# Rows for the second cross attention prepared two stages early, the last cross attention as one flow, causal masks by bf16 products

### What does this kernel compute?

```python
x = x + _L0_xattn_ref(_layernorm(x), ctx_1024, ...)     # differential attention
x = x + _L0_attn_ref(_layernorm(x), ...)                # self attention, 16 heads, rope
x = x + _L0_ffn_ref(_layernorm(x), ...)                 # 4 experts, top 2
x = x + _L1_xattn_ref(ctx_1024, _layernorm(x), mask)    # the second cross attention
x = x + _L1_attn_ref(_layernorm(x), ...)                # diagonal recurrence
x = x + _L1_ffn_ref(_layernorm(x), ...)                 # 8 experts, top 2
x = x + _L2_xattn_ref(_layernorm(x), ctx_1024, ...)
x = x + _L2_attn_ref(_layernorm(x), ...)                # causal self attention
x = x + _L2_ffn_ref(_layernorm(x), ...)                 # 8 experts, top 2
x = x + _L3_xattn_ref(_layernorm(x), ctx_1024, mask)    # the last cross attention
x = x + _L3_attn_ref(_layernorm(x), ...)                # causal, 32 largest scores of a row
x = x + _L3_ffn_ref(_layernorm(x), ...)
```

```python
x = layer_norm(x, ln_x_w, ln_x_b); latents = layer_norm(latents, ln_l_w, ln_l_b)
q = latents @ Wq
k, v = jnp.split(jnp.concatenate([x, latents], axis=1) @ Wkv, 2, axis=-1)   # 8 heads of 64
q = l2norm(q) * q_scale; k = l2norm(k) * k_scale
sim = jnp.where(full_mask, einsum(q, k) * 8, max_neg); out = softmax(sim) @ v
return layer_norm(out @ Wo, ln_o_w, ln_o_b)
```

### What does the change do?

1. `RowsAhead`: statistics, norm and transposes of batch 0's context rows for `cross1` are made in the self attention (norm) and the expert stage (transposes, and the statistics of batch 1) before it. `cross1` begins with the key steps of batch 0; the state's and latents' norms and the queries stand between the steps.
2. `cross3` is called once: queries of both halves are folded together, one pipeline of 32 units, one output product. Masks of batches 2 and 3 are spread inside units 4 and 6.
3. Both causal self attentions round identity and mask to bf16 on ScalarE and multiply those. In the last self attention the low half's shift stands after the first round of maxima instead of ahead of it, and the low half's division one round later.

```diff
+class RowsAhead:
+    def on_vector(self, dve, link, b):
+        M = self.M
+        for j in range(NT):
+            ins = dve.bn_stats(self.bn[:, 6 * j:6 * j + 6], M.ctxN[b][:, j, :])
+        link(ins)
+        for j in range(NT):
+            ins = dve.bn_aggr(self.stats[b][:, 2 * j:2 * j + 2], self.bn[:, 6 * j:6 * j + 6])
+        link(ins)
+        dve.tensor_scalar(self.devs[b], self.stats[b].rearrange("p (j k) -> p k j", k=2)[:, 1, :], EPS, None,
+                          ALU.add).then_inc(self.var.sem, 1)
...
+    def norm_on_scalar(self, act, tiles):
+        act.wait_ge(self.shifted.sem, self.shifted.at(1))
+        for j in tiles:
+            act.activation(self.rows[:, j, :], self.M.ctxN[0][:, j, :], ACT.Identity, bias=self.shifts[0][:, j:j + 1],
+                           scale=self.devs[0][:, j:j + 1])
+
+    def on_tensor(self, pe):
+        for bank, js in zip(self.banks, self.chunks):
+            for i, j in enumerate(js):
+                m = KV_TILES[j][1]
+                mm = pe.transpose(bank[:, P * i:P * i + m], self.rows[0:m, j, :], self.M.w("ident")[0:m, 0:m])
+            mm.then_inc(self.turned.sem, 1)
+
+    def on_scalar(self, act, chunks):
+        for c in chunks:
+            n = sum(KV_TILES[j][1] for j in self.chunks[c])
+            act.wait_ge(self.turned.sem, self.turned.at(c + 1))
+            act.activation(self.turned_rows[:, 512 * c:512 * c + n], self.banks[c][:, 0:n], ACT.Identity,
+                           bias=self.M.w("x1_ctx_b_col"), scale=self.M.w("x1_ctx_w_col")).then_inc(self.normed.sem, 1)
...
 def cross1 (TensorE, then VectorE)
                 if n >= 4:
                     pe.wait_ge(kn_made.sem, kn_made.at(n - 3 if n < NK else n - 1))
-                if j < NK - 1:
+                if n < NK - 1:
+                    lhs = ahead.turned_rows[:, n * P:n * P + m]
+                elif j < NK - 1:
                     pe.wait_ge(moved.sem, moved.at(at_turn[("x", n)] + 1))
...
-            row_stats(0, range(NT))
+            key_step(0)
             dve.wait_ge(norm.rstd.sem, norm.rstd.at(1))
...
-            row_sums(0)
+            key_step(1)
             dve.wait_ge(rstd.sem, rstd.at(1))
-            row_shift(0)
...
+            key_step(2)
+            dve.wait_ge(normed.sem, normed.at(2))
+            for b in range(3):
+                latent_rows(b)
+            key_step(3)
             for a in both_qb:
                 ins = dve.memset(a, 0.0)
             link(ins)
...
-            for n in range(NK + 2):
+            for n in range(4, NK + 2):
                 key_step(n)
+                if n in (6, 7):
+                    measure_queries(n - 6)
+                if n in (8, 9):
+                    scale_queries(n - 8)
+                if n in (13, 14):
+                    form_queries(n - 13)
                 beside_keys(n)
...
 def fold_queries
-            for h in range(heads):
-                mm = pe.matmul(M.psS[:, h * N:(h + 1) * N], weights[:, h * P:(h + 1) * P],
-                               M.xnT[:, ks[0] * P:ks[0] * P + N], start=True, stop=True)
-            mm.then_inc(done.sem, 1)
+            for k in BOTH:
+                for i, g in enumerate(groups):
+                    for h in range(g, min(g + 4, heads)):
+                        mm = pe.matmul(banks[k][i][:, (h - g) * P:(h - g + 1) * P], weights[:, h * P:(h + 1) * P], M.XNT(k),
+                                       start=True, stop=True)
+                    mm.then_inc(done.sem, 1)
...
 def cross3
+    def beside(dve, u):
+
+        if u in (4, 6):
+            dve.wait_ge(loaded[1].sem, loaded[1].at(64))
+            spread_mask(dve, 2 + (u - 4) // 2)
+        if u % 8 == 0:
+            dve.wait_ge(spread.sem, spread.at(2 * (u // 8 + 1)))
...
-    attend(nc, M, units=16, parts=lambda u: [(slice(0, P), qp[:, u * P:(u + 1) * P], u // 8)],
+    attend(nc, M, units=32, parts=lambda u: [(slice(0, P), qp[u // 16][:, (u % 16) * P:(u % 16 + 1) * P], u // 8)],
...
 def self_attention
+                ones, mask = mask_operands(M, SA_MASK)
+                pe.wait_ge(rounded.sem, rounded.at(2))
                 for g in range(4):
-                    pe.matmul(ps[:, 8 * g:8 * (g + 1), :], M.w("ident"),
-                              M.w("causal").unsqueeze(1).broadcast_to((P, 8, T)), start=True, stop=False,
-                              skip_group_check=True)
+                    pe.matmul(ps[:, 8 * g:8 * (g + 1), :], ones, mask.unsqueeze(1).broadcast_to((P, 8, T)), start=True,
+                              stop=False, skip_group_check=True)
...
 def self_attention_top
-            dve.wait_ge(scored.sem, scored.at(2))
-            of = mxL.rearrange("p (g x) -> p g x", g=2)
-            link(dve.tensor_reduce(of, psL, AX.X, ALU.max))
-            dve.tensor_tensor(flat(eL), psL, of.unsqueeze(3).broadcast_to((P, 2, 8, HALF)),
-                              ALU.subtract).then_inc(shifted_low.sem, 1)
...
-                    if k == 0 and turn == 2:
+                    if k == 0 and turn == 0:
+                        shift_low()
+                    if k == 0 and turn == 3:
                         divide_low()
```

More of the change, by code:

```diff
@@ L234, with attend @@
 BOTH = (0, 1)
-def attend(nc, M, *, units, parts, keys, values, bufs, pt, consume, bias=None, keep=None, scale=1.0, first=None, load=None):
+def attend(nc, M, *, units, parts, keys, values, bufs, pt, consume, bias=None, keep=None, scale=1.0, first=None, load=None, beside=None):
     tiles = CTX_TILES
@@ L358, in _ @@
                     weight(u - 1)
+                if beside is not None and u < units:
+                    beside(dve, u)
                 if u < units:
@@ L817, in cross0, with __init__, shift_on_vector, on_gpsimd @@
         stacked[i].passed(48 * len(range(i, NU, 3)))
+WIDE = S + T
+NK = len(KV_TILES)
+NB = 4
+R1_KT1, R1_SQ, R1_PAIR, R1_STATS = 0, 4 * WIDE, 4 * WIDE + 1024, 4 * WIDE + 1024 + 3 * P
+R2_ROWS, R2_KN, R2_QB, R2_LATT = 0, 3 * NK * P, 3 * NK * P + 1536, 3 * NK * P + 1536 + 1024
+assert R1_STATS + 2 * 4 * NT <= AWAY and R2_LATT + 2 * P <= AWAY
+class RowsAhead:
+    def __init__(self, M):
+        self.M = M
+        self.var, self.rstd, self.shifted, self.normed, self.turned = (
+            M.count("x1_" + n) for n in ("ctx_var", "ctx_rstd", "ctx_shift", "rows_ahead", "turned_ahead"))
+        self.rows = M.away(1, R2_ROWS, NK * P).rearrange("p (j d) -> p j d", d=P)
+        self.turned_rows = M.away(0, R1_KT1, NT * P)
+        self.bn = M.away(1, R2_KN, 6 * NT)
+        of = [M.away(0, R1_STATS + 4 * NT * b, 4 * NT) for b in range(2)]
+        self.stats, self.devs, self.shifts = [a[:, 0:2 * NT] for a in of], [a[:, 2 * NT:3 * NT] for a in of], \
+            [a[:, 3 * NT:] for a in of]
+        self.banks = [M.psD, M.psC, M.psB, M.psS[:, 1536:2048]]
+        self.chunks = [range(0, 4), range(4, 8), range(8, 12), range(12, 13)]
+    def on_vector(self, dve, link, b):
[8 more added lines that the diff above has]
+                          ALU.add).then_inc(self.var.sem, 1)
+    def shift_on_vector(self, dve, b):
+        dve.wait_ge(self.rstd.sem, self.rstd.at(1))
+        dve.scalar_tensor_tensor(self.shifts[b], self.stats[b].rearrange("p (j k) -> p k j", k=2)[:, 0, :], -1.0,
+                                 self.devs[b], ALU.mult, ALU.mult).then_inc(self.shifted.sem, 1)
+    def on_gpsimd(self, pool, b):
+        pool.wait_ge(self.var.sem, self.var.at(1))
+        pool.tensor_tensor(self.devs[b], self.devs[b], self.M.w("neg_half")[:, 0:NT], ALU.pow).then_inc(self.rstd.sem, 1)
+    def norm_on_scalar(self, act, tiles):
[15 more added lines that the diff above has]
+                           bias=self.M.w("x1_ctx_b_col"), scale=self.M.w("x1_ctx_w_col")).then_inc(self.normed.sem, 1)
+    def end(self, turned):
+        for c in (self.var, self.rstd, self.shifted):
+            c.passed(1)
+        if turned:
+            self.turned.passed(4)
+            self.normed.passed(4)
@@ L822, with mask_operands, round_mask, self_attention @@
 SA_M = SA_ATT + 4 * P
-assert SA_M + 4 * H <= EXPERTS0
-def self_attention(nc, M, n, *, rope, biased, causal, scale, load=None):
+SA_MASK = SA_M + 4 * H
+assert SA_MASK + 96 <= EXPERTS0
+def mask_operands(M, start):
+    return M.at(start, P // 2).bitcast(BF16), M.at(start + P // 2, T // 2).bitcast(BF16)
+def round_mask(act, M, start, done):
+    ones, mask = mask_operands(M, start)
+    act.activation(ones, M.w("ident"), ACT.Copy).then_inc(done.sem, 1)
+    act.activation(mask, M.w("causal"), ACT.Copy).then_inc(done.sem, 1)
+def self_attention(nc, M, n, *, rope, biased, causal, scale, load=None, ahead=None):
     proj, formed, queries, scored, shifted, expd, turned, moved, weighed, vals, cleared, v_formed, \
@@ L836, in self_attention @@
     chain_c = M.count("sa_dve_chain")
+    rounded = M.count("sa_mask_rounded")
     pre = n + "_"
@@ L919, in _ @@
         def _(act):
+            if causal:
+                round_mask(act, M, SA_MASK, rounded)
             norm.on_scalar(act)
```

(49 more changed lines are left out.)

200 lines of the change are left out of this document (95 added, 105 removed).

### Where does the old version spend its time?

How to read it: one execution, slowest core, us unless ns; L and a number is a source line. 1 busy time by engine, 2 the same in 40 slices (tenths; PEclk the granted TensorE clock), 3 DMA queues, 4 the chain that set the end, 5 groups by cost and what they waited for, 6 DMA issues and landing times. The chain is left out here.

```text
span 4481.1 us, 67732 instructions
## 1 busy us (share of the span) xinstructions
PE 3508.7 (78%) x24980; PEld 2513.5 (56%) x25068; DVE 2752.9 (61%) x6745; ACT 2155.2 (48%) x4166; POOL 1095.5 (24%) x693
## 2 busy tenths in 40 slices
PE   4776897899477698799857769889976767987996
PEld 3444565777345355577634536667754453566774
DVE  2886653466787664356678666436667866633665
ACT  2773652333476464244357546324436745632432
POOL 1553530000244453000035355100004525510000
PEclk9998998899798899899979889989988988998997
DMA  6550011011244002000144200300015510020001
GB/s 206 71 90 10 19 47 68 4 34 31 37 69 77 11 19 98 15 12 26 32 63 62 59 19 12 112 1 19 19 32 74 70 41 17 19 105 5 16 19 32
DMA packets 108118, 198.67 MB, mean 44 GB/s; under 512 B 9442, under 2 KB 84108, under 8 KB 105868
## 3 DMA queue, kind: packets, MB, share of 16 engines
q1 hardware_dynamic: 107788, 194.25, 19.5%
HBM read 141.23 MB, written 0.52 MB: 32 GB/s over the span
## 5 line engine op out<-in xcount | busy, mean ns | idle before, releaser
L211 POOL TENSOR_TENSOR stat<-stat,weights 128x2 f32<-128x2 f32 (+1 forms) x56 | 36.8, 656 | 2290.4 <-DVE stat L201 2168.9
L701 POOL TENSOR_TENSOR arena<-arena 128x1601 f32<-128x1601 f32 x120 | 431.8, 3599 | 318.1 <-DVE arena L746 318.1
L733 DVE TENSOR_SCALAR_CACHE_REDUCE arena<-scores_banks 128x1024 f32<-128x1024 f32 (+1 forms) x512 | 486.4, 987 | 36.6 <-PE scores_banks L544 35.9
L644 ACT ACTIVATE arena<-arena,small 128x1601 f32<-128x1601 f32 x256 | 418.8, 1636 | 131.8 <-DVE small L736 128.4
L1813 POOL TENSOR_TENSOR row_numbers<-row_numbers,weights 128x8 f32<-128x8 f32 (+1 forms) x224 | 377.7, 1687 | 416.2 <-DVE row_numbers L1860 413.6
L272 PE MATMUL scores_banks<-ctx_cols,arena 128*128 128x512 f32 (+3 forms) x1088 | 412.3, 528 | 37.7 <-PEq L2169 21.8
L298 PE MATMUL bank_d<-arena,ctx_rows 128*128 128x128 f32 (+3 forms) x3536 | 423.0, 277 | 4.3 <-DVE arena L2259 4.3
L298 PEld LDWEIGHTS bank_d<-arena,ctx_rows 128*128 128x128 f32 (+1 forms) x3536 | 405.3, 192 | 5.8 <-DVE arena L2259 5.8
L272 PEld LDWEIGHTS scores_banks<-ctx_cols,arena 128*128 128x128 f32 (+1 forms) x1088 | 197.5, 193 | 252.0 <-issue 233.5
L544 PE MATMUL scores_banks<-arena,weights 128*128 128x512 bf16 (+1 forms) x936 | 241.7, 343 | 123.2 <-DVE arena L733 80.0
L1859 DVE TENSOR_REDUCE row_numbers<-weights 128x8 f32<-128x512 f32 (+1 forms) x224 | 153.1, 683 | 213.5 <-ACT weights L1738 160.9
(11 more groups left out here) (438 smaller groups left out, 7859.4 us busy)
## 6 DMA issues: line engine op xcount, KB each, us to landing
arena<-weights SPq DMA_DIRECT2D x256, 150.1 KB, 4.5
weights<-in_weights SPq DMA_DIRECT2D x8, 4096.0 KB, 12.7
ctx_cols<-in_ctxT SPq DMA_DIRECT2D x34, 800.5 KB, 7.3
ctx_rows<-in_ctx SPq DMA_DIRECT2D x34, 768.0 KB
arena<-weights SPq DMA_DIRECT2D x128, 100.1 KB, 4.6
arena<-in_experts SPq DMA_DIRECT2D x4, 3072.0 KB, 10.1
weights<-in_weights SPq DMA_DIRECT2D x1, 11791.0 KB, 43.2
arena<-in_ctxT SPq DMA_DIRECT2D x8, 800.5 KB
```

What stands on the lines that cost most here:

```text
L644: act.activation(buf(u, s), buf(u, s), ACT.Exp, bias=negmax_col(u, s), accum_out=first_total(u) if s == 0 else second_total(u)).then_inc(p ...
L701: pool.tensor_tensor(buf(u, 0), buf(u, 0), buf(u, 1), ALU.add).then_inc(weights.sem, 1)
L733: dve.tensor_scalar(buf(u, s)[:, a:e], M.psS[:, a:e], 1.0, None, ALU.mult, ALU.max, accum_out=max_col(u, s, p)).then_inc(used.sem, 1)
```

### How fast was the old version?

| what | value |
|---|---|
| median of 3 runs | 4481.7 us |
| the profiled execution: time, span | 4482.94 us, 4481.1 us |
| granted TensorE clock, mean | 0.906 of full |
| busy: TensorE, VectorE, ScalarE, GpSimd | 78%, 61%, 48%, 24% |
| one pass of the loop (state norm of `cross1`, 384.07 to 1486.70) | 1102.6 us |
| first and second call of `cross3`, from norm to norm (835.42, 972.31, 1108.34) | 136.9 us, 136.0 us |
| output product of one half in `cross3`, L399 | 3.81 us |
| copy of the folded queries, L2198 | 1.88 us |
| one mask row operation in `cross3`, L2251 or L2252 | 0.98 us |
| last self attention: normed rows ready, high scores copied | 1109.67 us, 1123.37 us |
| statistics of 13 tiles of context rows, L1881 and L1886 | 2.60 us, 0.96 us |
| VectorE idle before the gates in the first expert stage | 2.07 us |

### Faster or slower?

Change in run time: -3.3%.

The kernel takes 4336.2 us (median of 4 runs, 4334.48 to 4342.0) against 4486.0 us before on the same chip: a ratio of 0.9673, 95% interval 0.9659 to 0.9687. The span of the profiled execution fell from 4481.1 to 4334.2 us, by 146.9 us or 36.7 us in each of four passes.

A forecast was written before the change was run, and what follows sets the result against it. TensorE was taken to bound a steady unit of the last cross attention, VectorE the second's start. Per pass 13.8 + 10 - 1 + 6.5 + 0.7 = 30 us, 120 in four: 4362; predicted 4364 us, range 4330 to 4408.

The forecast's parts named there:

- Second cross attention, forecast 10 us per pass: Start of second cross attention: key projection starts at once, latent norms and memsets move among key steps; 10 us saved, not 15.6.
- Last cross attention, forecast 13.8: Last cross attention: one flow turns the 31.0 us gap into 7.15, saving 23.8; after give-backs 13.8 us are left.
- the fold's 4.2: Start of last cross attention: folding queries, 5.4 us products and 1.9 copy, becomes 10.8 with copies beside: 4.2 us lost.
- The two pairs of mask operations inside the units: Last cross attention: mask operations inside units run mostly under TensorE's work and cost 1.5 us.
- The strongest way to slower: Last cross attention: lower clock in the gapless flow, units 8.2 instead of 7.15 us, costing 134 us, about 4496; slower 0.03.
- Last self attention, forecast 6.5: Last self attention: bf16 masks nearly end the transposes' wait, 3.7 us, and the low half's later shift saves 2.8.
- the new order: Last self attention: VectorE no longer waits for the low half once the high one is copied; some 2.8 us saved.
- Causal self attention of the third layer, forecast 0.7: The other causal stage, also with bf16 masks: gives 0.7 us.
- Expert stage ahead, forecast +1: Expert stage before second cross attention: 3.7 us of added statistics meet 2.1 us of VectorE idle time; 1 us lost.

### Why was the prediction right, and where it was not?

The time fell from 4486.0 to 4336.2 us, ratio 0.9673 (0.9659 to 0.9687). The forecast was 4364 us, range 4330 to 4408. The direction and the places were right; the fall was 150 us where 118 were forecast. The main cause of the outcome is the second cross attention: its first key projection starts with the stage, on rows that were normed and transposed two stages earlier, where it came 15.6 us later before. The stage takes 18.8 us less in each of four passes, half of the gain. With this part of the change alone the kernel took 4420.1 us against 4483.2, and the stage the same 275.5 us. The last cross attention gave 12.1 us per pass and the last self attention 5.5.

**Second cross attention, forecast 10 us per pass, measured 18.8: the term that was mis-sized.** I reckoned that the first key projection could start 15.6 us earlier, and that the key steps behind it would grow by 5.6, as VectorE was busy for about 36 of 40 us up to the first scores and 7 us of latent norms and memsets moved in. Starting at once was right. The key steps did not grow: from the first key projection to the sums of the last key tile they took 40.6 us before and 37.9 after. VectorE's share was read wrongly: it was busy for 32.8 of these 40.6 us, and up to the first scores for 35.5 of 47.9. And work also leaves those steps. Batch 1's statistics do: I charged them to the expert stage, and forgot to take them off here. With them put back alone, the stage took 5.8 us more. The norm, transposes and copies of batch 0's rows leave too: with those put back alone it took 3.0 us more. VectorE's copies of the formed queries, 3.0 us, moved behind the last key tile's sums; no run put them back. Forecast and the two measured parts make 10 + 5.8 + 3.0 = 18.8 us, but that is luck: the 10 us rested on the wrong share, and the stage varies by itself, as its unchanged instructions took 294.3 to 295.4 us in the passes of one execution (the kernel with the masks and the low half's order alone).

**What the order is worth.** With VectorE's norms and memsets ahead of the first key step, and all else as changed, the stage took 7.3 us more. So much of the gain comes from the order: the latents' norms stand between the key steps, so that the chain of a key tile over four engines runs while they are done. From the stage's start to the last key tile's sums, VectorE's idle time fell from 13.1 to 6.0 us, and its work by 11.2 us. By the Trainium skill (TensorE: Matmul & The Clock Gate, the table at its head) VectorE, ScalarE and GpSimd take instructions strictly in the order of their queues; the trace with the norms first agrees, as VectorE reached squares that were ready at 384.3 us only at 390.8. Put back one at a time, the three parts make 5.8 + 3.0 + 7.3 = 16.1 of the 18.8 us. The other 2.7 no run took apart; batch 0's statistics, 3.9 us of VectorE's work in the stage before, stayed ahead in all three runs.

**Last cross attention, forecast 13.8, measured 12.1.** The gap of 31.0 us between the two halves' units became a unit's 7.15 us, as said. Fold, norm and output product gave back 7.3 us at the two ends; I had 8.5, in which the fold's 4.2 is more than its own figures give (10.8 less 5.4 and 1.9 is 3.5). The miss is in two other terms. The two pairs of mask operations inside the units, 3.9 us, I took as mostly hidden and put at 1.5 us, for TensorE sets the pace of a steady unit. But they stand in early units, where VectorE's own work and its wait for ScalarE's exponential set it (6.83 us), and each of these units took 8.64 us; over the first 16 units 2.9 us are lost. And I put nothing for the first five units of the second half, which at the start of a call of their own ran at 6.83 to 6.97 us and now run at 7.15: 1.5 us.

**The strongest way to slower** was a lower clock in the long flow. It did not come: over the last cross attention the granted clock was 0.98 after and 0.97 before, and a unit kept its 7.15 us.

**Last self attention, forecast 6.5 (3.7 by the masks, 2.8 by the new order), measured 5.5.** The mask products no longer hold the transposes, and the high half's scores are copied 4.8 us sooner after the norm, more than I had. VectorE then starts on their maxima after 0.1 us instead of 4.1. But after the first round it waits 2.1 us for the low half's scores, and their shift of 1.4 us stands there too, so that the new order gives about 0.5 us and not 2.8. The forecast had no wait behind the first round. The two steps are told apart here by the trace; no run had only one of them.

**Causal self attention of the third layer, forecast 0.7, measured 0.2.** VectorE began 0.9 us sooner after the norm, and lost 0.7 of it to slower products: behind the short bf16 masks the first four projection products took 2.07 us instead of 1.13, with 0.51 of the clock granted instead of 1.00. The forecast took the products at their old length.

**Expert stage ahead, forecast +1, measured +0.8.** With the transposes and copies taken out of it again it still took 29.24 us, with the statistics of batch 1 taken out 28.83, against 28.47 before. So the statistics cost 0.4 us; the other 0.4 is not assigned.

**What no step spoke of.** Stages whose instructions did not change moved by up to 4 us per pass with the clock that TensorE was granted. With only the last cross attention in one flow, that stage gained 12.4 us per pass, and the causal self attention of the third layer lost 3.8, so that the total fell by 34 us and not by 50. With only the rows ahead it lost 2.8, and with only the masks and the low half's order 1.2 in the mean. In the whole change it lost nothing. The three parts alone give 111 us, the whole about 148: 31 us of the difference are this stage. What decides when the grant changes in it is left open; no run here was made to steer it.

### What carries over to other kernels?

When work is taken out of a pipelined stage, list everything that leaves each step of the engine that sets its pace, not only what stands ahead of the first step; here the forgotten part was worth 5.8 of 18.8 us. Read that engine's busy share from the very stretch that is meant: here about 36 us of work were taken to fill 40 and stood in 47.9. A prologue that one engine must do in any case belongs between the first steps of the pipeline, once these have their input: placed ahead of them instead, VectorE's norms and memsets cost 7.3 us, most of the 9 us that they take. Judge the parts of a change by the times of their stages; totals of parts that differ by some 15 to 40 us in 4400 can hide or feign a gain when another stage's clock is granted differently.

### What did the runs show of the hardware?

The granted clock can differ from pass to pass in one execution and between kernels that run the same stage. The kernel with only the last cross attention in one flow has the causal self attention of before. Up to the product of queries and keys each instruction of the stage has the same length and distance as there, within 0.1 us; from then on they differ. Timeline of the kernel before, the 32 products of probabilities and values:

```profile
786.41 4.01 PE L906 MATMUL bank_d<-arena 128*128 128x32 f32 x32
```

and the same 32 in the kernel with only the one flow:

```profile
788.30 6.87 PE L908 MATMUL bank_d<-arena 128*128 128x32 f32 x32
```

The windows that hold them (eighth figure from the left, behind the five engines, is the granted clock). Before:

```profile
774.00:782.00 8.00, 1.66 (x130) 1.46 (x128) 7.60 (x13) 0.59 (x1) 0.00 (x0) 0.83 0.01 2
782.00:790.00 8.00, 7.06 (x47) 6.66 (x48) 4.43 (x5) 3.64 (x6) 0.00 (x0) 0.71 0.00 0
```

With only the one flow:

```profile
775.00:783.00 8.00, 2.28 (x130) 2.08 (x128) 6.92 (x13) 0.00 (x0) 0.00 (x0) 0.62 0.01 2
783.00:791.00 8.00, 6.43 (x30) 6.03 (x30) 5.06 (x6) 4.28 (x6) 0.00 (x0) 0.50 0.00 0
```

0.50 is the lower level, 1.2 GHz, throughout; 0.71 is a mixture with 2.4 GHz. In both kernels TensorE had worked for some 7.5 of 8 us ahead of these windows and then stood idle for most of the next 8, while VectorE formed the queries. By the Trainium skill (TensorE: Matmul & The Clock Gate, What's actually happening) the point at which the clock changes is not tied to a kernel's own instructions, so that the same sequence can meet it at another place; the trace agrees: with only the masks and the low half's order changed, the causal self attention of the third layer took 32.41 us in the first pass of an execution and 29.65 us in the third.

A lower clock can come with work that leaves TensorE. In all 12 passes of the three kernels with fp32 masks (the kernel before, the one flow alone, the rows ahead alone) the first four projection products of the causal self attention of the third layer took 1.13 us. With bf16 masks they took 2.07 us in 19 of 20 passes of five kernels, and 1.13 in one. So the lower clock came with the shorter masks, but the masks alone do not decide it.

The mask products cost far less in bf16: in the last self attention they ran from 1107.29 to 1113.98 us in fp32 and from 1075.35 to 1076.22 us in bf16, 6.7 us against 0.9.
